# PSUM banks of a two-layer graph network shared out anew, and the one-hot rows built three lots ahead

**Profile.** The page is one execution under the profiler, slowest core; times in us unless marked ns, Lnnn a source line. Parts: engine busy times, 40 slices in busy tenths (PEclk is TensorE's granted clock), DMA queues, the critical chain, the costliest instruction groups (busy, mean ns, idle before and its releaser), DMA issues.

```text
span 3000.4 us, 46825 instructions
## 1 busy us (share of the span) xinstructions
PE 2384.9 (79%) x16140; PEld 1771.9 (59%) x16140; DVE 1411.8 (47%) x3745; ACT 1314.8 (44%) x3298; POOL 1720.4 (57%) x1743
## 2 busy tenths in 40 slices
PE   1466677766877788887888888887899999989999
PEld 1455566655666566665666656666666666644544
DVE  6234555554555555555555555554542222221444
ACT  6435555544555454555454545555544343300000
POOL 1666666666566666666666666666666666534000
PEclk8578878888888899999989989998999999999999
DMA  8234444445454454654655565545555545456554
GB/s 264 85 106 141 126 139 158 141 142 165 128 159 153 156 186 146 204 165 145 206 158 172 167 190 169 170 152 158 176 155 152 157 146 155 127 169 194 160 159 136
DMA packets 298701, 475.45 MB, mean 158 GB/s; under 512 B 37557, under 2 KB 230500, under 8 KB 298468
## 3 DMA queue, kind: packets, MB, share of 16 engines
q0 software_dynamic: 83088, 228.17, 26.4%
q1 hardware_dynamic: 198646, 161.35, 17.8%
q10 hardware_dynamic: 16734, 82.93, 7.1%
HBM read 363.33 MB, written 108.98 MB: 157 GB/s over the span
## 4 chain that ended last, share of the span: by engine, by line
PE 56%; another core or an unknown queue 14%; ACT 12%; issue 10%; DVE 4%; DMA 0%; DVEq 0%; ACTq 0%; POOL 0%; SPq 0%; POOLq 0%
PE ps_slot L1461 15%; PE ps_aux L1534 12%; PE ps_slot L1534 12%; PE ps_proj L1493 9%; PE ps_slot L1507 5%; ACT gap_f L1163 4%; ACT staging_f L1123 3%; ACT onehot_f L1171 2%; ACT acc_f L1109 2%; DVE hots_f L1343 1%; PE ps_slot L1559 1%; DVE hots_f L1341 1%; PE ps_slot L1477 0%; ACT h_f L1148 0%
## 5 line engine op out<-in xcount | busy, mean ns | idle before, releaser
L999 POOL DMA_INDIRECT rows_f<-table,idxT x1617 | 1613.5, 998 | 875.0 <-issue 407.0
L1461 PE MATMUL ps_slot<-onehot_f,rows_f 128*128 128x128 f32 x6468 | 933.7, 297 | 72.1 <-issue 43.9
L1461 PEld LDWEIGHTS ps_slot<-onehot_f,rows_f 128*128 128x128 f32 x6468 | 867.5, 209 | 108.8 <-issue 65.9
L1123 ACT ACTIVATE staging_f<-ps_slot 128x400 bf16<-128x400 f32 x768 | 359.2, 499 | 977.0 <-remote 551.6
L1341 DVE TENSOR_TENSOR hots_f<-iota_m_f,key_e_f 128x400 bf16<-128x400 bf16 x768 | 438.1, 570 | 470.7 <-remote 305.0
L1507 PE MATMUL ps_slot<-hots_f 128*128 128x100 bf16 x3072 | 257.4, 220 | 399.2 <-issue 187.5
L1163 ACT ACTIVATE gap_f<-iota,keyT 128x128 bf16<-128x128 bf16 x1617 | 526.6, 393 | 6.6 <-PEq L112 4.2
L1507 PEld LDWEIGHTS ps_slot<-hots_f 128*128 128x128 bf16 x3072 | 190.7, 117 | 458.9 <-issue 367.6
L1534 PE MATMUL ps_aux<-abuf_f,stash_f 128*128 128x512 bf16 x1800 | 442.5, 397 | 20.2 <-issue 19.8
L1534 PE MATMUL ps_slot<-abuf_f,stash_f 128*128 128x512 bf16 x1800 | 442.7, 401 | 12.5 <-issue 6.3
L1254 DVE TENSOR_TENSOR acc_f<-ps_slot,acc_f 128x272 f32 (+1 forms) x561 | 239.8, 428 | 398.2 <-remote 193.7
(11 more groups left out here) (159 smaller groups left out, 949.1 us busy)
## 6 DMA issues: line engine op xcount, KB each, us to landing
counts_d<-staging_f ACTq DMA_DIRECT2D x96, 800.0 KB
abuf_f<-counts_d SPq DMA_DIRECT2D x120, 640.0 KB
stash_f<-table SPq DMA_DIRECT2D x32, 960.0 KB
rows_f<-table,idxT POOLq DMA_INDIRECT x1683
table<-hs_f SPq DMA_DIRECT2D x50, 192.0 KB
table<-xres SPq DMA_DIRECT2D x10, 640.0 KB, 6.4
x_d<-x_f SPq DMA_DIRECT2D x50, 128.0 KB
acc_f<-x_d SPq DMA_DIRECT2D x50, 128.0 KB, 3.8
```

Of the source, the lines that this page charges most:

```text
L999: eng.indirect_dma_start(rows0[:, k, c, :], None, V["table0"], bass.IndirectOffsetOnAxis(ap=idxT[:, n * LOT + c:n * LOT + c + 1], axis=0)) ...
L1123: eng.activation(staging[:, h % 2, :, (w % HSUB) * SUB:(w % HSUB + 1) * SUB], ps_slot[:, COUNT_BANK + w % 2, 0:SPAN * MW].rearrange("p (d ...
L1461: eng.matmul(o[:, b * W:(b + 1) * W], rows0[:, k, c, b * P:(b + 1) * P], onehot[:, n % HOTS, c, :], start=(c == 0), stop=(c == LOT - 1))
```

**Old kernel.**

| quantity | value |
|---|---|
| median of 3 runs | 3000.89 us (3000.18 to 3004.36) |
| profiled execution, its own time | 3004.51 us |
| span of the profiled execution | 3000.4 us |
| TensorE (PE) busy | 2384.9 us, 79% |
| GpSimd (POOL) busy | 1720.4 us, 57% |
| VectorE (DVE) busy | 1411.8 us, 47% |
| ScalarE (ACT) busy | 1314.8 us, 44% |
| mean granted TensorE clock | 0.908 |
| gathers of layer one, L999 | 1617, mean 998 ns |
| count matmuls, L1507 | 3072, mean 220 ns |
| dense matmuls, L1534 | 3600, mean 397 and 401 ns |

**Task.**

```python
def layer0(node_repr, weight, bias, edge_index, edge_types):
    h_all = jnp.einsum('ni,roi->rno', node_repr, weight)
    msgs = h_all[edge_types, src]
    return jax.ops.segment_sum(msgs, dst, num_segments=N) + bias
def layer1(x, edge_index, W, b):              # self loops are added to src and dst
    h = x @ W
    norm = dinv[src] * dinv[dst]              # dinv = rsqrt(degree)
    out = jax.ops.segment_sum(norm[:, None] * h[src], dst, num_segments=N) + b
    return jax.nn.leaky_relu(out, negative_slope=0.2)
h = jnp.maximum(_layernorm(x), 0.0)
x = x + layer0(h, ...)
h = jnp.maximum(_layernorm(x), 0.0)
x = x + layer1(h, ...)
```

**Patch.** The lots keep banks 0 to 2 in layer one and use two of them in the tail. The counts have banks 3 to 5 in turn, where they had 3 and 4. The dense pieces use `ps_aux` alone in layer one, and `ps_aux` and the three count banks in turn from the end of layer one; the closings use four banks in turn (0, 1, 2 and the projection's). There are six one-hot buffers instead of three, and the windows are counted and evacuated three slots behind the building of their rows (LEAD = 3) instead of one. A half is stored three slots behind its last evacuation, where it was two. In layer one the plan places at most one dense piece in a slot and none in the slot behind one. All closings start after the last gathered lot. The making of the keys (`offsets`, `window_keys`) is cut into two steps in neighbouring slots and begins earlier.

```diff
--- before.py
+++ after.py
@@ -23,11 +23,14 @@
 HOTS = 5
 AHEAD = 4
 NBANK = 3
-NHOT = 3
+NHOT = 6
 WRAP = 3
 COUNT_BANK = 3
+NCOUNT = 3
+LEAD = 3
+STEPS = 2
 SEAM = 8
-FIRST_WIN = 14
+FIRST_WIN = 13
 NOUT = 4
 PROJECT_AT = (3, 7)
 
@@ -694,18 +697,20 @@
         self.win = {}
         for w in range(D.nsub):
             self.win.setdefault(FIRST_WIN + w * last_window // D.nsub, []).append(w)
-        counted = [FIRST_WIN + ((g + 1) * GROUP * D.nw - 1) * last_window // D.nsub + 9 for g in range(D.groups)]
+        counted = [FIRST_WIN + ((g + 1) * GROUP * D.nw - 1) * last_window // D.nsub + LEAD + 9 for g in range(D.groups)]
         self.look, self.fetch, self.count_at, self.key_at, self.turn_at = {}, {}, {}, {}, {}
         for b in range(D.sets):
             due = FIRST_WIN + b * P * last_window // D.nsub
-            self.look[due - 40 if b else 0] = b
-            self.count_at[due - 38 if b else 0] = b
-            self.fetch[due - 26 if b else 3] = b
-            self.key_at[due - 16 if b else 6] = b
-            self.turn_at[due - 14 if b else 7] = b
+            self.look[due - 50 if b else 0] = b
+            for i in range(STEPS):
+                self.count_at[(due - 48 if b else 0) + i] = (b, i)
+            self.fetch[due - 32 if b else 5] = b
+            for i in range(2):
+                self.key_at[(due - 18 if b else 8) + i] = (b, i)
+            self.turn_at[due - 14 if b else 10] = b
         self.turn_win = {}
         for n, b in self.turn_at.items():
-            self.turn_win[b] = min(w for m, ws in self.win.items() if m >= n for w in ws)
+            self.turn_win[b] = min(w for m, ws in self.win.items() if m + LEAD > n for w in ws)
         stored = [(BATCH * (b + 1) + 1) * LOTS + 18 for b in range(D.batches)]
         stored[-1] = self.nlot + SEAM
         self.units, self.stash, self.pieces = [], [], {}
@@ -719,13 +724,15 @@
         while todo or selfs or half or n < self.tail + self.tlot:
             pe = max(pe, n * 3.8)
             if n < self.nlot:
-                pe += 1.4 + 0.28 * len(self.win.get(n - 1, ())) + (3.45 if n >= LOTS and n % LOTS in PROJECT_AT else 0.0)
+                pe += 1.4 + 0.28 * len(self.win.get(n - LEAD, ())) + (3.45 if n >= LOTS and n % LOTS in PROJECT_AT else 0.0)
             elif n == self.nlot:
                 pe += 14.0
             elif self.tail <= n < self.tail + self.tlot:
                 pe += 0.6
             limit = (n + 1) * 3.8 + (3.0 if n < self.nlot else 0.0)
             while (half or todo or selfs) and pe + 1.6 <= limit and len(self.pieces.get(n, ())) < (2 if n < self.tail + self.tlot else 4):
+                if n < self.nlot and (n in self.pieces or n - 1 in self.pieces):
+                    break
                 if not half:
                     u = self.choose(D, n, todo, selfs, counted, stored)
                     if u is None:
@@ -751,7 +758,11 @@
         ready = [(max(self.tail + LOTS * (t + 1) + 1, at[self_done] + 1), t) for t in range(D.tg)]
         for g in range(D.groups):
             ready += [(at[self.group_done[g]] + 1, D.tg + GROUP * g + i) for i in range(GROUP)]
-        ready.sort()
+        ready = sorted((max(r, self.tail + self.tlot + 2), t) for r, t in ready)
+        order = [u for n in sorted(self.pieces) for u in self.pieces[n]]
+        early = sum(len(self.pieces[n]) for n in self.pieces if n < self.nlot)
+        self.bank = [0 if i < early else (i - early) % 4 for i in range(len(order))]
+        self.before = [max([j for j in range(i) if self.bank[j] == self.bank[i]], default=None) for i in range(len(order))]
         self.fin, slot, here = {}, self.tail, 0
         self.order = [t for _, t in ready]
         for k, (r, t) in enumerate(ready):
@@ -799,8 +810,9 @@
         V[k] for k in ("idxT", "iota", "iota4", "ident", "identb", "dinv", "ps_slot", "ps_proj", "ps_aux"))
     table1, x1_d = V["table1"], V["x1_d"]
     counts_d = nc.dram_tensor("counts_d", (D.td * HALVES, P, T * HW), bf16).ap()
-    dense_bank = (ps_slot[:, 5, :], ps_aux[:, :])
-    close_bank = (ps_slot[:, COUNT_BANK, 0:DF], ps_slot[:, COUNT_BANK + 1, 0:DF])
+    dense_bank = (ps_aux[:, :], ps_slot[:, COUNT_BANK + 2, :], ps_slot[:, COUNT_BANK + 1, :], ps_slot[:, COUNT_BANK, :])
+    close_bank = (ps_slot[:, 0, 0:DF], ps_slot[:, 1, 0:DF], ps_slot[:, 2, 0:DF], ps_proj[:, 0:DF])
+    NCLOSE = len(close_bank)
 
     with ExitStack() as ctx:
         def sb(name, shape, dt):
@@ -926,8 +938,11 @@
         dense_units = [u for u, x in enumerate(PL.units) if x[0] >= 0]
         dense_no = {u: i for i, u in enumerate(dense_units)}
 
+        def count_bank(w):
+            return ps_slot[:, COUNT_BANK + w % NCOUNT, :]
+
         def turned(b):
-            return ps_slot[:, COUNT_BANK + PL.turn_win[b] % 2, :].bitcast(bf16)
+            return count_bank(PL.turn_win[b]).bitcast(bf16)
 
         def piece_no(u, half):
             return 2 * u + half
@@ -1121,7 +1136,7 @@
                     eng.wait_ge(s_cw[h % 2], 16 * (h // 2))
                 eng.wait_ge(s_cnt, w + 1)
                 eng.activation(staging[:, h % 2, :, (w % HSUB) * SUB:(w % HSUB + 1) * SUB],
-                               ps_slot[:, COUNT_BANK + w % 2, 0:SPAN * MW].rearrange("p (d t) -> p t d", t=T), ACT.Copy).then_inc(s_ev, 1)
+                               count_bank(w)[:, 0:SPAN * MW].rearrange("p (d t) -> p t d", t=T), ACT.Copy).then_inc(s_ev, 1)
 
             def copy_keys(b):
 
@@ -1182,9 +1197,9 @@
                     build_onehot(n + AHEAD)
                 if n - 1 in PL.turn_at:
                     copy_keys(PL.turn_at[n - 1])
-                for w in PL.win.get(n - 1, ()):
+                for w in PL.win.get(n - LEAD, ()):
                     evacuate(w)
-                for w in PL.win.get(n - 3, ()):
+                for w in PL.win.get(n - LEAD - 3, ()):
                     if w % HSUB == HSUB - 1:
                         store_counts(w // HSUB)
                 s, j = divmod(n, LOTS)
@@ -1250,7 +1265,7 @@
                     home, cols, a = sums_g, NB, s * P
                     eng.wait_ge(s_da, adds)
                 win = home[:, :, a:a + 2 * P][:, :, bass.ds(off[j], WIN)]
-                part = ps_slot[:, n % NBANK, 0:cols * WIN].rearrange("p (q w) -> p q w", w=WIN)
+                part = ps_slot[:, n % NBANK if n < PL.nlot else (n - PL.nlot) % 2, 0:cols * WIN].rearrange("p (q w) -> p q w", w=WIN)
                 eng.tensor_tensor(win, part, win, ALU.add).then_inc(s_acc, 1)
 
             def degree(t):
...
@@ -1369,9 +1388,9 @@
                     eng.wait_ge(s_acc, lots_added)
                 to = home[:, half, a:a + n]
                 if first:
-                    eng.tensor_copy(to, dense_bank[half][:, 0:n]).then_inc(s_da, 1)
+                    eng.tensor_copy(to, dense_bank[PL.bank[i]][:, 0:n]).then_inc(s_da, 1)
                 else:
-                    eng.tensor_tensor(to, dense_bank[half][:, 0:n], to, ALU.add).then_inc(s_da, 1)
+                    eng.tensor_tensor(to, dense_bank[PL.bank[i]][:, 0:n], to, ALU.add).then_inc(s_da, 1)
 
             def close(k):
 
@@ -1379,7 +1398,7 @@
                 if k == 0:
                     eng.wait_ge(s_proj, T)
                 eng.wait_ge(s_pj, k + 1)
-                eng.scalar_tensor_tensor(yy[:, k % 2, :], close_bank[k % 2], dinv[:, t:t + 1], V["bias1"][:, :],
+                eng.scalar_tensor_tensor(yy[:, k % 2, :], close_bank[k % NCLOSE], dinv[:, t:t + 1], V["bias1"][:, :],
                                          ALU.mult, ALU.add).then_inc(s_y, 1)
                 eng.wait_ge(s_y, k + 1)
                 eng.scalar_tensor_tensor(hh[:, k % 2, :], yy[:, k % 2, :], 0.2, yy[:, k % 2, :], ALU.mult, ALU.max).then_inc(s_lk, 1)
@@ -1434,13 +1453,13 @@
                     eng.wait_ge(E["deg"], T)
                     eng.memset(sums_g[:, :, :], 0.0).then_inc(s_gz, 1)
                     eng.wait_ge(s_gz, 1)
-                for w in PL.win.get(n - 2, ()):
+                for w in PL.win.get(n - LEAD - 1, ()):
                     if w % HSUB == HSUB - 1:
                         add_own(w // HSUB)
                 if n in PL.count_at:
-                    offsets(PL.count_at[n])
+                    offsets(*PL.count_at[n])
                 if n in PL.key_at:
-                    window_keys(PL.key_at[n])
+                    window_keys(*PL.key_at[n])
                 for w in PL.win.get(n, ()):
                     build_hot(w)
                 for k in PL.fin.get(n - 1, ()):
@@ -1465,12 +1484,12 @@
 
             def sum_second(n):
                 q, j = divmod(n, LOTS)
-                o = ps_slot[:, n % NBANK, :]
                 m = n - PL.nlot
+                o = ps_slot[:, m % 2, :]
                 k = m % RING1
                 eng.wait_ge(s_rows1[k], 16 * LOT * (m // RING1 + 1))
                 eng.wait_ge(s_od, 3 * (q + 1))
-                eng.wait_ge(s_acc, n - NBANK + 1)
+                eng.wait_ge(s_acc, max(PL.nlot, n - 1))
                 for b in range(NB):
```

(53 more changed lines are left out.)

**After the run.** Change in run time: -0.19%.

The changed kernel took 2995.75 us (median of 29 runs), the kernel before, on the same chips, 3003.92 us (30 runs). The ratio is 0.9981, with a 95% interval of 0.9972 to 0.9990: faster by 0.2%, some 6 us, where 2850 us had been forecast. The profiled execution of the changed kernel has a span of 2991.3 us.

The account below looks back on a forecast made before the run. Neither TensorE's 2027 us nor the gathers' 2021 us alone explained layer one's 2539 us; hand-over waits lay on top. 3001 - 250 + 49 + 27 plus some 23 us of new waits gave 2850 us, range 2770 to 2980.

Parts of the forecast that it names:

- waits for ScalarE and for one-hot rows would go: Layer one, 300 to 2250 us: count matmuls wait 158 us for ScalarE and 34 us for one-hot rows; added buffers bridge most.
- the place it showed: In the timeline, VectorE and ScalarE both stand still for 8 to 9 us, and TensorE stops 4.8 us behind them.
- 250 of 352 us of waits would turn into time: Layer one: about 250 of 352 us of count matmul waits go, making it about 2290 us, 4.25 us a lot.
- dense pieces move to the tail: From layer one to the tail: perhaps 15 dense pieces at 3.24 us each, adding 49 us.
- the closings stand alone at the end, 27 us: End of the gathered lots: more closings wait for it and stand alone, 20 at 1.33 us of VectorE, adding 27 us.
- the single dense bank costs 23 us of waits: Dense pieces on their single bank: some 23 us of new waits added to the sum.
- late stores of the counts could turn the result over: Counts' stores, one lot later, ScalarE waiting: 96 stores losing 3 us more give about 3040 us; slower overall had chance 0.13.

**Why the prediction was wrong.**

The main cause: in layer one, while GpSimd gathers, TensorE is held up by something that the added buffers did not touch. Where it no longer stops for VectorE or ScalarE, it stops between its own instructions. The trace shows these stops as waits without a named releaser, called unnamed waits here. From the kernel before to the changed one the waits of the count matmuls for ScalarE and for one-hot rows fell from 201 us to 78 us, and the unnamed waits rose from 277 us to 339 us. Those among them that stand before an instruction with no semaphore to wait for rose from 72 us to 191 us. TensorE's busy time rose by 12 us although five dense pieces, 16 us, had left.

Undoing only the lead of three lots gave the trade by itself: 89 us more of named waits, 72 us less of unnamed ones, layer one 2513 us in both. The test of the cause was to leave the gathers of layer one out. The unnamed waits then went from 339 us to 13 us, and the same change was worth 2.3% (2360.87 us with it; without it 2416.89 us, each beside a kernel before of about 2960 us) instead of 0.2%.

The prediction's steps, one by one:

- **That waits for ScalarE and for one-hot rows would go: right, though the reason was read wrongly.** It had seen 192 us of them and 160 us of unnamed ones at the count matmuls between 300 and 2250 us. Over all of layer one the named ones fell by 124 us. But it took them for slow hand-over by ScalarE and VectorE. At the place it showed, both engines stood still until 1556 us for counts that TensorE had ended at 1550.5 us by the trace, since TensorE's signals came at 1556.1 us. The waits for ScalarE were in part TensorE's own lateness, told under another name.
- **That 250 of 352 us of waits would turn into time: wrong, and this is the step that failed.** It took TensorE's and GpSimd's busy times (2027 us, and 2021 us with its issue gaps) as the only floors, and nothing else as able to fill the time set free. All waits of TensorE at instructions that do wait for a semaphore, named or not, fell by some 160 us, from 443 to 284 us. But 119 us came back before instructions that wait for none, and TensorE's busy time grew by 28 us beyond the five pieces that left. Layer one became 26 us shorter, and 16 us of that is the work of these pieces. More freedom did not help either: with the one-hot rows built once, 611 us less of VectorE's work, the kernel gained 0.1%, which is within the intervals, and the unnamed waits rose to 375 us.
- **That dense pieces move to the tail: right in kind, too large in size.** Six moved by the layout and not fifteen, and five of them, 16 us, count in the trace, where 49 us had been forecast; the tail grew by 17 us.
- **That the closings stand alone at the end, 27 us: wrong.** By the layout of the slots they start in the same slot in both kernels, since none was ready before the gathered lots were through; by the traces the first starts 181 us behind the last lot of layer one before, and 180 us after. The growth of the tail is that of the five pieces; 1 us is left over for the closings.
- **That the single dense bank costs 23 us of waits: too large.** TensorE's waits for VectorE at the dense pieces of layer one are 5 us. This goes with the spacing, the rule that a slot of layer one has at most one dense piece and the next one none. With the spacing taken out these waits came to 53 us, and the kernel was 1.2%, 37 us, slower, 1.0104 of the kernel before. So the bank that was given to the counts needs the spacing, and the spacing moves 16 us of work to the tail.
- **That late stores of the counts could turn the result over: not seen.** The waits of the count matmuls for ScalarE fell, from 164 us to 72 us. Where ScalarE had stood still before an evacuation, it began 95% of them within 0.1 us of a signal of TensorE's counts, so it was hardly ever the stores that it waited for.

What of the 0.2% belongs to which part: the lead of three lots gave nothing (0.9958 of the kernel before without it, 0.9981 with it). What is left, 0.4%, is due to the third count bank, the spacing, the split key steps and the tail together; of these only the spacing was taken out by itself.

What holds TensorE's instructions up is only half settled. It comes with the gathers, and not with their bytes: with a quarter of each row, 71 MB instead of 228 MB in that queue, the kernel took as long as before (1.0003) and the unnamed waits were 357 us. That leaves GpSimd's work of issuing them, and the number of rows; no run parts those.

Late fetching of instructions is an obvious suspect, and the traces speak against it. The Trainium skill, page "Runtime: NRT & Kernel Launch", section "Instruction fetch mechanics", says that an engine's instructions are streamed in by DMA in blocks of 16 KiB, and that the cost of crossing into a new block is mostly hidden. The size agrees with the trace: 132 packets with 2.16 MB in one of the two instruction queues, 16.4 KB each. With one matmul in place of four for the counts, 4608 instructions of TensorE fewer, that queue has 114 packets, so it is TensorE's. In layer one its packets take 1.06 us on average with the gathers and 1.08 us without, as many in both (115), 21 us and 16 us apart in the median. And the unnamed waits do not bunch behind these packets: of 339 us only 18 us end within 2 us of a packet's start, where an even spread would give some 30 us. So the trace agrees that the cost of a block is mostly hidden, with the gathers too. What else holds TensorE's instructions and signals while GpSimd gathers stays open.

A fixed toll for a number of instructions is not it: 14% fewer instructions of TensorE, one matmul in place of four for the counts, made the kernel 13 us faster and not 120 us, and the waits for ScalarE rose by 35 us as the unnamed ones fell by 33 us.

**What to carry to other kernels.**

Before a wait is counted as a gain, look at what the engine would do instead. Where its timeline shows late starts inside a run of matmuls that wait for no semaphore, something holds the engine itself, and freeing it of its partners can move time from a named row of the waits to an unnamed one. Look also at the partner that a wait is put down to: if it stood still and started only upon a late signal of the waiting engine, a buffer more between the two removes the name and not the cause. When a bank is taken from one use and given to another, price both: here the kernel with a single dense bank took 37 us more where the dense pieces were not spaced out.

**What the runs showed of the hardware.**

Indirect gathers on GpSimd slowed TensorE beyond the waits for their rows, which were 14 us in layer one with and without most of the gathers. With the gathers the same matmuls of layer one kept TensorE busy for 2039 us, at a mean granted clock of 0.90, and its waits without a releaser were 339 us. Without them it was 1789 us, 0.98 and 13 us. From the end of a count matmul to the start of the evacuation that waited for it passed 1.27 us in the median with the gathers (390 evacuations before which ScalarE stood still) and 0.04 us without (158); in the kernel before the change it was 1.15 us and 0.04 us.

Quartering the gathered bytes, which cut the gathers' share of the DMA engines from 26.1% to 11.8%, changed the kernel's time by 0.2% and not for the better (1.0003, 0.9985 to 1.0020, of the kernel before; the changed kernel 0.9981). TensorE's instruction packets of 16.4 KB took as long with the gathers as without, 1.06 and 1.08 us on average.
